# Attention scores from split, duplicated queries and keys in one-pass products, and a first embedding from 126 rows

## The edit

Scores: the projections of q and k give each head twice, side by side in 32 rows, in two groups of four heads (`g`), so they run twice. An fp32 value is split into its fp32r rounding ("hi") and the rest ("lo"). ACT writes k_hi and the hi part of q, DVE the rest of each, and GpSimd masks the rest of k into k_lo. A head's 32 rows of q_hl hold q's hi and its lo part, those of k_hi the same hi twice, so one one-pass product gives (q hi + q lo) by k hi. For ST a second one-pass product of k_lo by q_max adds q hi by k lo and, through a row of ones in k_lo, the negated maximum; DVE puts the maximum into q_max, where ACT used to copy it.

Embedding: for pairs 0 and 1 each of DVE, ACT and GpSimd packs some of the three shifts, shift 0 straight into the 126-row tile, and ACT issues two DMA transfers an image for the others. They are embedded like the later pairs, and their own copy of the weights (wfirst) is gone. The packing of pairs 2 and 3 waits for these transfers instead of for the embedding. The orders of all engines are new. SP no longer loads wtok; ACT does so first of all.

```diff
...
-            return (halves(packed[n][rows, s, 0:blocks(s), :])[:, :, :, 0:HALF], by_shift(raw_of(n)[rows, :], s))
+            dst = packed[n][rows, s, 0:blocks(s), :] if s else patches[n][m][0:ROWS, 0:blocks(s), :]
+            return halves(dst)[:, :, :, 0:HALF], by_shift(raw_of(n)[rows, :], s)
 
...
-                        pool.wait_ge(tok_done, ln_count(n - 1))
+                        pool.wait_ge(first_hopped[n - 2][0], 32)
+                        pool.wait_ge(first_hopped[n - 2][1], 32)
...
+            def keep_k_lo(n, g, m=None):
+                at = columns(m, 1)
+                pool.wait_ge(k_raw_ready, qk_nth(n, g, m))
+                upto(pool, score_t_done, 8 * (n - NQ + 1))
+                nc.gpsimd.tensor_scalar(k_lo[n % NQ][:, at, g, :], k_raw[:, g, at, :], mask_lo, max_row[g],
+                                        ALU.mult, ALU.add).then_inc(k_lo_ready, 1)
 
...
-                for s in range(1, 2 + m):
-                    dst, src = share(s, n, m)
-                    nc.scalar.activation(dst, src, ACT.Copy).then_inc(packed_act, 1)
+                dst, src = share(2, n, m)
+                nc.scalar.activation(dst, src, ACT.Copy).then_inc(packed_act, 1)
+
+            def hop_first(n, m):
+                if n == 0 and m == 0:
+                    act.wait_ge(blank_set, 1)
+                for s, done, count in ((2, packed_act, 2 * n + m + 1), (1, packed_dve, 3 * n + m + 1)):
+                    act.wait_ge(done, count)
+                    act.dma_start(patches[n][m][ROWS * s:ROWS * (s + 1), 0:blocks(s), :],
+                                  packed[n][BASE * m:BASE * m + ROWS, s, 0:blocks(s), :]
+                                  ).then_inc(first_hopped[n][m], 16)
 
...
-            def keep_q(n, m=None):
-                act.wait_ge(q_done, ln_nth(n, m))
+            def keep_q_sub(n, g, m=None):
+                at = columns(m, 1)
+                act.wait_ge(q_done, qk_nth(n, g, m))
+                if n == 0:
+                    act.wait_ge(consts_in, 16)
+                upto(act, q_hl_ready, qk_count(n) + g - 1 if n else 0)
+                nc.scalar.activation(q_sub[:, g, at, :],
+                                     q_bank(n, m)[:, columns(m, W)].rearrange("p (m t) -> p m t", t=W),
+                                     ACT.Identity, bias=qb_hi[g], scale=mask_hi).then_inc(q_sub_ready, 1)
+
+            def keep_k_hi(n, g, m=None):
+                act.wait_ge(k_done, qk_nth(n, g, m))
                 if n == 0:
                     act.wait_ge(consts_in, 16)
                 upto(act, score_t_done, 8 * (n - NQ + 1))
-                for e, (mask, bias) in enumerate(((mask0, qb0), (mask1, qb1))):
-                    last = nc.scalar.activation(q[n % NQ][:, columns(m, 1), e, :],
-                                                q_bank(n, m)[:, columns(m, W)].rearrange("p (m t) -> p m t", t=W),
-                                                ACT.Identity, bias=bias, scale=mask)
-                last.then_inc(q_ready, 1)
-
-            def keep_k(n, m=None):
-                act.wait_ge(k_done, ln_nth(n, m))
-                if n == 0:
-                    act.wait_ge(consts_in, 16)
-                upto(act, score_t_done, 8 * (n - NQ + 1))
-                nc.scalar.activation(k[n % NQ][:, columns(m, 1), :],
+                nc.scalar.activation(k_hi[n % NQ][:, columns(m, 1), g, :],
                                      k_bank(n, m)[:, columns(m, W)].rearrange("p (m t) -> p m t", t=W),
-                                     ACT.Identity, bias=kb).then_inc(k_ready, 1)
+                                     ACT.Identity, bias=kb[g]).then_inc(k_hi_ready, 1)
 
...
-            def keep_neg_max(i):
-                act.wait_ge(max_t_done, i + 1)
-                upto(act, score_t_done, 4 * (i - 1))
-                nc.scalar.activation(neg_max[i % 2][:, :], PV[:, 0:W], ACT.Copy).then_inc(neg_max_ready, 1)
 
...
-                dst, src = share(0, n, m)
-                nc.vector.tensor_copy(dst, src).then_inc(packed_dve, 1)
+                if m == 1:
+                    dve.wait_ge(blank_set, 1)
+                for s in (1, 0)[0:m + 1]:
+                    dst, src = share(s, n, m)
+                    nc.vector.tensor_copy(dst, src).then_inc(packed_dve, 1)
 
...
+            def keep_q_hl(n, g, m=None):
+                at = columns(m, 1)
+                dve.wait_ge(q_sub_ready, qk_nth(n, g, m))
+                upto(dve, score_t_done, 8 * (n - NQ + 1))
+                nc.vector.scalar_tensor_tensor(
+                    out=q_hl[n % NQ][:, at, g, :],
+                    in0=q_bank(n, m)[:, columns(m, W)].rearrange("p (m t) -> p m t", t=W),
+                    scalar=qb[g], in1=q_sub[:, g, at, :].bitcast(F32), op0=ALU.add, op1=ALU.subtract)\
+                    .then_inc(q_hl_ready, 1)
+
+            def keep_k_raw(n, g, m=None):
+                at = columns(m, 1)
+                dve.wait_ge(k_hi_ready, qk_nth(n, g, m))
+                upto(dve, k_lo_ready, qk_count(n) + g - 1 if n else 0)
+                nc.vector.scalar_tensor_tensor(
+                    out=k_raw[:, g, at, :],
+                    in0=k_bank(n, m)[:, columns(m, W)].rearrange("p (m t) -> p m t", t=W),
+                    scalar=kb[g], in1=k_hi[n % NQ][:, at, g, :].bitcast(F32), op0=ALU.add, op1=ALU.subtract)\
+                    .then_inc(k_raw_ready, 1)
+
+            def add_max(i):
+                n, m = divmod(i, 2)
+                dve.wait_ge(max_t_done, i + 1)
+                upto(dve, score_t_done, 4 * (i - 1))
+                nc.vector.scalar_tensor_tensor(
+                    out=q_max[i % 2][:, :, :], in0=q_hl[n % NQ][:, m, :, :].bitcast(F32), scalar=mask_lo,
+                    in1=PV[:, 0:W].unsqueeze(1).to_broadcast([128, G, W]), op0=ALU.mult, op1=ALU.add)\
+                    .then_inc(q_max_ready, 1)
+
             def maximum(i, s):
                 qt, half = divmod(s, 2)
                 dve.wait_ge(score_done, 4 * i + s + 1)
                 if s == 0:
                     upto(dve, max_t_done, i - 1)
                 nc.vector.reduce_max(
-                    row_max[i % 2][:, qt, 64 * half:64 * half + 64].rearrange("p (b c) -> p b c", b=2)[:, :, 0:E2],
-                    SA[0:T, :, 0:E2 * W].rearrange("p b (e t) -> p b e t", e=E2)[:, :, :, 0:KT],
+                    row_max[i % 2][:, qt, 64 * half:64 * half + 64].rearrange("p (b c) -> p b c", b=2)[:, :, DK:DK + G],
+                    SA[0:T, :, 0:G * W].rearrange("p b (g t) -> p b g t", g=G)[:, :, :, 0:KT],
                     AX.X).then_inc(max_ready, 1)
 
...
             def embed_image(n, m):
-                pe.wait_ge(wfirst_in[m], 16)
                 if n == 0 and m == 0:
-                    pe.wait_ge(blank_set, 1)
+                    pe.wait_ge(wtok_in, 16)
                 if n == 1 and m == 0:
                     pe.wait_ge(h_tok_ready, 1)
-                    pe.wait_ge(k_ready, 1)
-                if n == 1 and m == 1:
-                    pe.wait_ge(third_done, 1)
-                p = slice(BASE * m, BASE * m + ROWS)
-                for tt in range(2):
-                    c = (2 * m + tt) * D
-                    for s in range(SHIFTS):
-                        if tt == 0 and s == 0:
-                            pe.wait_ge(packed_dve, 2 * n + m + 1)
-                        if tt == 0 and (s == 1 or s == 2 and m == 1):
-                            pe.wait_ge(packed_act, 3 * n + s + m)
-                        if tt == 0 and s == 2 and m == 0:
-                            pe.wait_ge(packed_pool, n + 1)
-                        for t in range(blocks(s)):
-                            b = SHIFTS * t + s
-                            last = mm(embed_bank(n, m)[0:T, c:c + D], packed[n][p, s, t, tt * T:(tt + 1) * T],
-                                      wfirst_sb[p, b, :], start=b == 0, stop=s == SHIFTS - 1 and t == blocks(s) - 1)
-                last.then_inc(third_done if n == 1 and m == 0 else tok_done, 1)
+                    pe.wait_ge(k_raw_ready, 2)
+                if m == 0:
+                    pe.wait_ge(packed_pool, n + 1)
+                else:
+                    pe.wait_ge(packed_dve, 3 * n + 3)
+                pe.wait_ge(first_hopped[n][m], 32)
+                embed_tile(n, m, 0)
+                last = embed_tile(n, m, 1)
+                if n == 0 or m == 1:
+                    last.then_inc(tok_done, 1)
 
...
-            def project_q(n, m=None):
+            def project_q(n, g, m=None):
                 at = columns(m, W)
                 pe.wait_ge(xhat_ready, ln_nth(n, m))
                 if n == 0:
                     pe.wait_ge(qkv_in, 16)
-                mm(q_bank(n, m)[:, at], wq_sb, xhat[:, at], start=True, stop=True).then_inc(q_done, 1)
-
-            def project_k(n, m=None):
+                    upto(pe, q_hl_ready, qk_nth(n, g, m) - 1 if g else 0)
+                elif g:
+                    pe.wait_ge(k_raw_ready, qk_nth(n, 0, m))
```

(146 more changed lines are left out.)

290 lines of the change are left out of this document (138 added, 152 removed).

## The computation

```python
patches = x.reshape(128, 3, 14, 14, 14, 14).transpose(0, 2, 4, 1, 3, 5).reshape(128, 196, 588)
h = concat([token, einsum('bsd,hd->bsh', patches, W) + b], axis=1) + pos    # 128 x 197 x 128
n = layernorm(h)
Q, K, V = [einsum('bnd,hdk->bhnk', n, w) + bias for w, bias in qkv]         # 8 heads, 16 wide
P = softmax(einsum('bhqk,bhmk->bhqm', Q, K) / 4)
h = h + transpose(einsum('bhqm,bhmk->bhqk', P, V), (0, 2, 3, 1)).reshape(128, 197, 128) @ out_w.T
h = h + gelu(layernorm(h) @ tril(W1).T + b1) @ tril(W2).T + b2
```

## Baseline

| | before |
|---|---|
| median of 3 runs | 288.34 us (286.75 to 289.25) |
| profiled execution | 289.4 us |
| span of the slowest core in it | 287.6 us |
| busy PE, weight loads | 258.8, 200.4 us |
| busy DVE, ACT, POOL | 134.1, 123.8, 105.5 us |
| DMA moved | 16.67 MB |

### One profiled run, no edit

How to read it: one execution, slowest core, us unless ns; L and a number is a source line. 1 busy time by engine, 2 the same in 40 slices (tenths; PEclk the granted TensorE clock), 3 DMA queues, 4 the chain that set the end, 5 groups by cost and what they waited for, 6 DMA issues and landing times.

```text
span 287.6 us, 5959 instructions; the slowest of 8 cores (283.0 to 287.6 us)
## 1 busy us (share of the span) xinstructions
PE 258.8 (90%) x2456; PEld 200.4 (70%) x2456; DVE 134.1 (47%) x294; ACT 123.8 (43%) x189; POOL 105.5 (37%) x110
## 2 busy tenths in 40 slices
PE   7696989999696897998999999999999999899873
PEld 3296969898543685876687787778868857667551
DVE  4304540001585445564436545745645574746053
ACT  2240035000232524535534648634557576468541
POOL 0200200000792007859906765700750543612530
PEclk9955555555755999998899999999999999999888
DMA  6999942800049980491784004200000100002002
GB/s 98 126 118 118 107 52 45 86 0 0 0 137 111 170 106 1 135 116 30 165 93 123 2 2 131 60 2 2 0 2 1 48 13 0 2 2 57 2 0 56
DMA packets 16446, 16.67 MB, mean 58 GB/s; under 512 B 1554, under 2 KB 14570, under 8 KB 16420
## 3 DMA queue, kind: packets, MB, share of 16 engines
q1 hardware_dynamic: 16308, 15.70, 34.4%
q10 hardware_dynamic: 112, 0.60, 1.2%
HBM read 9.03 MB, written 1.61 MB: 37 GB/s over the span
## 4 chain that ended last, share of the span: by engine, by line
PE 58%; issue 22%; POOL 8%; DMA 4%; DVE 4%; ACT 3%; POOLq 0%; SPq 0%; DVEq 0%; ACTq 0%
PE ST L686 9%; PE EMB L616 8%; PE PV L746 8%; PE ST L693 5%; PE ST L600 4%; PE EMB L600 4%; DMA first_raw<-in_x 4%; POOL packed L279 4%; PE SA L678 3%; POOL x_tok L294 3%; PE FFN L777 3%; PE PV L757 2%; PE QKV L654 2%; ACT probs L380 2%; PE QKV L648 1%
## 5 line engine op out<-in xcount | busy, mean ns | idle before, releaser
L483 DVE TENSOR_REDUCE row_max<-SA 100x4 fp32r<-100x792 f32 x64 | 62.9, 982 | 78.4 <-PE SA L678 78.0
L380 ACT ACTIVATE probs<-ST 100x800 f32<-100x800 f32 x62 | 51.9, 837 | 61.7 <-PE ST L693 61.1
L678 PE MATMUL SA<-k,q 32*100 32x198 f32 x512 | 63.6, 369 | 5.0 <-DVE row_max L483 5.0
L686 PE MATMUL ST<-q,k 32*100 32x400 f32 x248 | 59.7, 558 | 5.1 <-ACT probs L380 2.8
L285 POOL TENSOR_TENSOR rstd<-var,neg_half 100x4 f32<-100x4 f32 (+1 forms) x18 | 17.3, 960 | 127.1 <-DVE var L465 127.1
L678 PEld LDWEIGHTS SA<-k,q 32*100 32x100 f32 x512 | 40.6, 172 | 8.0 <-DVE row_max L483 5.4
L294 POOL TENSOR_SCALAR x_tok<-h_tok,moments,rstd 100x128 f32<-100x128 f32 x56 | 43.7, 794 | 1.5
L693 PE MATMUL ST<-neg_max,pick 32*100 32x200 f32 x248 | 42.0, 415 | 0.0
L600 PE MATMUL EMB<-wfirst_sb,packed 42*100 42x128 f32 x168 | 35.4, 407 | 3.2 <-DVE packed L440 3.2
L600 PEld LDWEIGHTS EMB<-wfirst_sb,packed 42*100 42x100 f32 x168 | 34.4, 275 | 4.8 <-issue 4.8
L279 POOL COPY packed<-raw 84x980 f32<-84x980 f32 (+1 forms) x18 | 30.9, 1759 | 0.0
(11 more groups left out here) (102 smaller groups left out, 301.3 us busy)
## 6 DMA issues: line engine op xcount, KB each, us to landing
raw<-in_x SPq DMA_DIRECT2D x42, 150.1 KB
patches<-packed SPq DMA_DIRECT2D x24, 164.1 KB
patches<-packed SPq DMA_DIRECT2D x12, 131.2 KB
out<-out_sb SPq DMA_DIRECT2D x14, 98.0 KB
first_raw<-in_x SPq DMA_DIRECT2D x6, 150.1 KB
wfirst_sb<-in_wfirst ACTq DMA_DIRECT2D x2, 294.0 KB
wtok_sb<-in_wtok SPq DMA_DIRECT2D x1, 315.0 KB
ffn_sb<-in_ffn_weights SPq DMA_DIRECT2D x1, 256.0 KB, 16.9
```

The source lines that it names most:

```text
L380: nc.scalar.activation(probs[i % 2][:, kt, 2 * half:2 * half + 2, :], score_t_banks(unit)[0:T, :, 0:E2 * W], ACT.Exp, scale=DK ** -0.5)\
L483: nc.vector.reduce_max(row_max[i % 2][:, qt, 64 * half:64 * half + 64].rearrange("p (b c) -> p b c", b=2)[:, :, 0:E2], SA[0:T, :, 0:E2 * W ...
L678: return mm(SA[0:T, b, e * W:e * W + KT], q[n % NQ][r, m, e, qt * T:(qt + 1) * T], k[n % NQ][r, m, 0:KT], start=True, stop=True)
L686: return mm(score_t_banks(4 * i + s)[0:T, b, 0:E2 * W], k[n % NQ][r, m, kt * T:(kt + 1) * T], q[n % NQ][r, m, :, :], start=True, stop=False)
```

## A guess before measuring

PE was taken as the limit in the steady stage, its embedding as on the chain at the start. 288 us less 28 (start) and 8 (steady stage) gave about 252 us; 238 to 270 us, 8 times in 10.

## Timing with the edit

New time over old: 0.838, so faster.

The kernel after takes 241.38 us (median of 3 runs, 241.31 to 243.62) against 288.34 us: a ratio of 0.838, 95% interval 0.829 to 0.846, or 47 us less. The ratios leave out executions in which one die ran longer than the other at a lower clock.

What follows compares the result with a forecast made beforehand.

Steps and rivals of the forecast that it cites:

- The start: PE's embedding of the first four images and the chain around it: 24 us less at least, perhaps 32; 28 counted.
- the steady stage: The later stage, where PE is the limit: cheaper scores less added projections and waits, 8 us saved of 12.
- The embedding from 126 rows: First four images: twenty records take about 5 us at half clock against some 12, 28 us less for four.
- The hop: Added transfer per image at the start while DMA engines are full: 4 us allowed once, as later images overlap it.
- less likely to fall into it: At the start, the FFN weights' mask less likely to fall into the next pairs' packing; no size of its own.
- A unit of scores: One unit of PE's score products in the steady stage: 0.7 us instead of about 1.1, 24 us for about 60.
- waits would eat 4 of the 12 us left: Steady stage: DVE's maximum still lies between two units of scores, so waits leave 8 us of 12.
- DVE's added passes: Steady stage: six more DVE passes a pair, about 0.5 us each by the maximum's 0.98 us for 792 columns.
- The added projections: Doubled q and k projections on PE: two times 0.75 us more a pair, 12 us in all.
- The rival, the clock: PE granted half speed beyond the start: 333 us with 30 units at half clock, 292 with 15; slower by over 1%: 0.06.

## Afterwards

### Why the prediction was right, and where its terms were off

The forecast was 252 us, 238 to 270, and faster; 241.4 us came, 47 us less instead of 36. Direction and cause were right. The start came out as forecast, in part by luck, and the steady stage was mis-sized.

**The main cause.** Two independent reductions of PE's own work, on a path that PE sets. With the new scores on the old embedding the kernel took 260.5 us, and the stretch from the ninth to the last row maximum was 139.2 us (before 163.1, after 139.0). With the new embedding on the old scores it took 259.3 us, with the ninth maximum at 67.8 us (before 96.4, after 72.8) and the stretch still at 161.5 us. With the new kernel's score products declared plain fp32 and all else kept it took 298.7 us, and the stretch 189.9: the passes of the products are what the scores gain.

**The start: 28 us forecast, 23.6 us measured up to the ninth maximum**, or 27.8 at equal work, as after also does 4.2 us of later embedding by then. PE's busy time before this cut fell by 34.7 us (82.8 to 48.0), and its idle time rose by 11.1. The sum is near, but its terms were not: the embedding gave more, the transfer cost more, and a term without a size filled the rest. That they cancel is luck.
- The embedding from 126 rows was sized rightly for each clock: 20 records took 4.56 us mostly at half clock (5 forecast) and 2.35 to 2.60 us nearer full clock (2.5 forecast), where 56 records took 10.9 to 12.3 us. But the sum took half clock for all four images. They took 13.5 us together instead of 47.6, 34 us less where 28 were forecast.
- The hop, the DMA transfer that brings the packed rows of an image into the 126-row tile, was forecast at 4 us, once. Its transfer took 11.3 us beside the image loads, and the first embedding began 9.8 us later than before. The fourth image still ended 24.0 us earlier.
- That the mask of the FFN weights would be "less likely to fall into it" was a term without a size. Before, DVE's first product of this mask took 7.55 us beside GpSimd's packing instead of 0.28. Moved ahead in the otherwise unchanged kernel it gave 5 us (284.2 against 289.2). The Trainium skill's "GPSIMD Engine Reference", section "Key points", says that GpSimd shares its SBUF interfaces with VectorE and contends with DVE instructions that have two SBUF inputs; both inputs of this product lie in SBUF, and the trace agrees, 7.55 against 0.28 us.

**The steady stage: 8 us forecast, 24.1 us measured, about 20 at equal work.** This is the step that was mis-sized, mainly in two terms.
- A unit of scores was forecast at 0.7 us and took 0.62, against 1.11 before: 0.49 us times the 55 units in the stretch are 27 us there, where the forecast counted 0.4 us times 60, 24 us. The Trainium skill's "FP8 and Floating Point Precision", section "TensorE Precision Notes", has true FP32 as four passes through the array. The traces agree: two records of 0.33 us for 198 or 200 plain fp32 columns that follow each other every 0.17 us, 0.34 us a product, against one record of 0.25 us that follows after 0.09.
- That waits would eat 4 of the 12 us left was wrong: they ate none and 2 us of idle time went besides, which is 6 of the 12 us by which the stage was missed. DVE's added passes were real (busy time in the stretch 89.6 to 110.2 us, some 0.63 us for each of 400 columns where 0.5 was forecast), but PE's idle time in it fell, from 7.1 to 5.0 us.

The added projections were forecast at 12 us in all, 9 for the six pairs of the stretch, and cost 10.4 there (21.4 us for 48 records against 11.0 for 24). The windows that carry the sum, the first of before and the second of after (length, busy PE, weight loads, DVE, ACT, POOL, granted clock, DMA share, GB/s):

```profile
96.41:259.50 163.09, 156.03 (x1890) 119.35 (x1888) 89.64 (x207) 89.32 (x142) 77.96 (x78) 0.99 0.26 50
```

```profile
72.78:211.80 139.02, 134.06 (x1659) 101.26 (x1651) 110.21 (x238) 93.36 (x138) 84.25 (x89) 1.00 0.26 49
```

PE's busy time fell by 22.0 us: 27 us of scores, less 10.4 us of projections, 4.2 us of embedding that was done before the cut, and about 1.6 us that before lost to a clock of 0.83 between 130 and 140 us. (A core of before that kept the full clock took 161.5 us for the stretch, with PE busy for 154.4.) These sum to 22.4. With 2.1 us less idle time the stretch fell by 24.1 us.

**Where the two halves overlap.** By their ratios they save 10.3% and 10.6%, together 20.9%; the whole change saves 16.2%. In the cuts of the traces, the sum of the halves is 31.5 us at the start, 25.5 in the stretch and 5.0 at the end, against 23.6, 24.1 and 0.4 for the whole: 13.9 us too much. The mask's move, 5.2 us at the start, is in both halves. So are the 1.6 us of clock that before lost in the stretch: both halves ran there at 1.00. At the end the slowest core of the whole took 27.7 us at a clock of 0.71. Its other seven cores took 23.8 to 24.2 us at 0.89 to 0.93, near the 24.0 us at 0.93 of the kernel with the new scores alone. The slowest core and core 3 of the same execution of after:

```profile
211.80:239.50 27.70, 20.12 (x166) 14.19 (x164) 10.10 (x35) 10.47 (x17) 8.34 (x10) 0.71 0.08 21
```

```profile
211.85:235.80 23.95, 16.49 (x166) 11.58 (x164) 10.04 (x35) 10.57 (x17) 8.34 (x10) 0.89 0.09 25
```

With the same records the difference, 3.7 us, is PE's busy time at the lower clock. Mask and clock together are some 10 of the 13.9 us. The rest, most of it at the start, isn't attributed.

**The rival, the clock.** A kernel with less PE work losing its clock for long was the way to end slower. In the stretch of after it was 1.00, so that didn't come; it came in its tail, for the 3.7 us above. It did come elsewhere: with the new embedding and one-pass products on rounded, unsplit q and k in the order of before, the kernel took 251.3 us, 10 us more than after with less to do, at a granted clock of 0.87 in the stretch; the drops to half came behind 2 us with PE busy for 0.87 and 1.01 us. The clock wasn't all of that: PE was also idle for 9.6 us of that stretch, against 5.0 in after. With each projection of that kernel issued twice the clock was 0.92, the idle time 9.7 us and the kernel's time 257.3 us. The Trainium skill's "TensorE: Matmul & The Clock Gate", section "What's actually happening", says that the throttled state is the default and activity releases it; the trace agrees in direction, the half clock following idle PE. What after's order alone is worth, and what the split costs in it, wasn't isolated.

### What to carry to other kernels

Where one engine is busy for 95% of a stretch at full clock, price a change by that engine's own time per unit, and don't discount it for busier engines beside it unless the trace shows it waiting for them. Size a transfer added at a time of full DMA engines by that time's traffic. Compare the parts of a change by stages as well as by totals: two halves that each save 30 us and together 47 count something twice, here a single moved DVE operation worth 5 us and about 5 us of clock. And look at the other cores of the same execution: where the work is the same, they show what the clock alone costs.

### What the runs showed of the hardware that wasn't expected

Less work for TensorE isn't always less time. Two kernels had score products of the same columns and types. The one with single projections and without the split's passes on DVE, ACT and GpSimd, but in the order of before, needed 155.0 us for the stretch at a mean granted clock of 0.87, with PE idle for 9.6 us. The other needed 139.0 us at 1.00, with PE idle for 5.0.

A DVE product of two 128 x 128 fp32 operands in SBUF took 7.55 us instead of 0.28. It started 2.8 us into a row of six GpSimd copies, which took 10.2 us together, and ended right behind the last of them: it waited out all that were left, and not only the one that was running.
